# Reading back the routed rows: waiting for all row writes or only those that carry tokens, and which engine adds each token's two rows

**Profiler page.** How to read it: one execution, slowest core, us unless ns; L and a number is a source line. 1 busy time by engine, 2 the same in 40 slices (tenths; PEclk the granted TensorE clock), 3 DMA queues, 4 the chain that set the end, 5 groups by cost and what they waited for, 6 DMA issues and landing times.

```text
span 736.6 us, 15414 instructions
## 1 busy us (share of the span) xinstructions
PE 640.7 (87%) x5389; PEld 419.1 (57%) x5389; DVE 439.9 (60%) x1309; ACT 420.7 (57%) x749; POOL 302.3 (41%) x488
## 2 busy tenths in 40 slices
PE   4857899999999999999978876988894999999997
PEld 3623344444444444544535654666663899899993
DVE  2689786878787676868724478565770322222227
ACT  5320667666676767666665676776431555555550
POOL 4141423233432514231313357666570355444552
PEclk9957999999999999999989989899997999999999
DMA  8542233334343344332542401211136487877779
GB/s 179 180 158 86 89 107 118 123 109 138 108 144 97 127 135 145 120 103 74 178 137 91 137 26 55 88 51 46 45 100 185 125 228 222 225 231 215 232 206 321
DMA packets 85853, 100.97 MB, mean 137 GB/s; under 512 B 12960, under 2 KB 68040, under 8 KB 85680
## 3 DMA queue, kind: packets, MB, share of 16 engines
q1 hardware_dynamic: 76752, 87.19, 38.5%
q0 software_dynamic: 4544, 9.45, 3.6%
q10 hardware_dynamic: 4480, 3.35, 1.9%
HBM read 60.28 MB, written 37.57 MB: 133 GB/s over the span
## 4 chain that ended last, share of the span: by engine, by line
PE 50%; DVE 11%; DMA 11%; SPq 8%; issue 7%; POOL 6%; ACT 6%; POOLq 0%; ACTq 0%; DVEq 0%
PE ps_pv L1265 7%; PE ps_s L1440 7%; PE ps_r L1450 7%; DVE row_max L1637 4%; PE ps_r L1220 3%; DMA arena<-slots_d 3%; PE ps_pv L1336 3%; PE ps_r L1217 3%; PE ps_s L1328 3%; PE ps_s L1248 2%; PE ps_r L1358 2%; PE ps_s L1344 2%; PE ps_pv L1358 2%; DMA arena<-y_d 2%; PE ps_r L1195 2%
## 5 line engine op out<-in xcount | busy, mean ns | idle before, releaser
L1637 DVE TENSOR_REDUCE row_max<-ps_r 128x1 f32<-128x384 f32 (+3 forms) x384 | 206.9, 593 | 69.6 <-PE ps_r L1220 68.5
L970 ACT ACTIVATE arena<-ps_s 128x1024 f32<-128x1024 f32 (+1 forms) x192 | 159.1, 880 | 63.9 <-PE ps_s L1248 63.0
L1220 PE MATMUL ps_r<-arena 128*128 128x384 bf16 (+3 forms) x512 | 122.4, 311 | 0.0
L1217 PE MATMUL ps_r<-later_q,ident_b 128*128 128x128 bf16 (+1 forms) x384 | 93.1, 249 | 24.9 <-DVE row_max L1637 15.2
L941 POOL DMA_INDIRECT y_d<-arena,target x78 | 75.0, 961 | 96.2 <-DVE arena L1841 84.0
L1217 PEld LDWEIGHTS ps_r<-later_q,ident_b 128*128 128x128 bf16 x384 | 36.3, 98 | 87.9 <-DVE row_max L1637 41.3
L1265 PE MATMUL ps_pv<-arena 128*32 128x512 f32 (+3 forms) x1024 | 83.9, 446 | 0.1
L1837 DVE TENSOR_TENSOR arena<-ps_r,arena_early 128x256 f32<-128x256 f32 x39 | 16.6, 425 | 107.5 <-PE ps_r L1450 107.5
L895 POOL DMA_INDIRECT slots_d<-arena,slots x64 | 65.0, 1016 | 27.5 <-issue 17.7
L1248 PE MATMUL ps_s<-arena 51*128 51x256 bf16 (+3 forms) x512 | 60.7, 302 | 0.0
L1220 PEld LDWEIGHTS ps_r<-arena 128*128 128x128 bf16 x512 | 51.7, 101 | 13.9 <-issue 3.4
(11 more groups left out here) (239 smaller groups left out, 1124.8 us busy)
## 6 DMA issues: line engine op xcount, KB each, us to landing
arena<-in_ew SPq DMA_DIRECT2D x30, 514.0 KB
ctx_d<-ctx_raw SPq DMA_DIRECT2D x32, 256.0 KB, 3.6
arena<-q_d SPq DMA_DIRECT2D x64, 102.0 KB
arena<-k_d SPq DMA_DIRECT2D x64, 96.0 KB
arena<-slots_d SPq DMA_DIRECT2D x39, 132.0 KB, 3.1
arena_early<-in_ew SPq DMA_DIRECT2D x9, 514.0 KB
arena<-y_d SPq DMA_DIRECT2D x8, 512.0 KB, 6.4
q_d<-arena_early SPq DMA_DIRECT2D x8, 384.0 KB, 3.0
```

What stands on the lines that cost most here:

```text
L970: act.activation(dst, src, ACT.Exp, scale=SCALE).then_inc(exp_done, 1)
L1217: pe.matmul(diag, ident_b[:], later_q[:].unsqueeze(1).to_broadcast([P, len(js), P]), start=True, stop=False, skip_group_check=True)
L1220: mm = pe.matmul(bnk[:, k * keys:(k + 1) * keys], q_st[b % 2][:, g, j, i * P:(i + 1) * P], k_st[b % 2][:, g, j // 2, 0:keys], start=False, ...
L1637: dve.reduce_max(row_max[:, m % 2, js[0] % 2, j:j + len(js), i], src, AXIS.X).then_inc(max_taken, 1)
```

**Timings so far.**

| | before |
|---|---|
| time, median of 3 (lowest to highest) | 739.7 us (738.35 to 740.21) |
| the profiled execution: time, span | 738.35 us, 736.6 us |
| mean granted TensorE clock | 0.952 |
| busy: TensorE, VectorE, ScalarE, GpSimd | 87%, 60%, 57%, 41% |
| chain that ended last: TensorE, VectorE, DMA | 50%, 11%, 11% |
| HBM traffic | 60.28 MB read, 37.57 MB written |

**Task.**

```python
def layer(x, ...):                        # x: 8 x 512 x 128, f32
    ...
    x = x + ga * attention_block(h)       # 16 heads, causal, low-rank weights, MLP
    h = layernorm(x) * (1 + cb) + sb
    return x + gb * ffn(h)

def ffn(h):                               # 8 experts, two for each of the 4096 tokens
    normed = rms_norm(h) * norm_weight
    shared = relu(normed @ sw1 + sb1) @ sw2 + sb2
    flat = normed.reshape(-1, 128)
    scores, idx = top_k(sigmoid(flat @ router_w.T), 2)
    w = scores / (sum(scores, -1) + 1e-6)
    h = relu(einsum('td,edh->teh', flat, ew1) + eb1)       # edh: 8 x 128 x 512
    eo = einsum('teh,eho->teo', h, ew2) + eb2
    return shared + einsum('teo,te->to', eo, comb_of(w, idx))
```

**Change tried.** SyncE waits for the puts of all 39 tiles before it issues the reads of `y_d`, as constants; `map_puts`, its seven operations on VectorE, the four register loads of SyncE and its wait behind the reads are gone, and the last tile's loads stand in the common loop. The identity matmuls are gone as well: GpSimd, behind its last put, adds the two rows for batches 2 and 5 in place, and VectorE adds them for the other six.

```diff
--- before.py
+++ after.py
@@ -461,8 +461,6 @@
...
             biased, res = dead.take(HALVES, D), dead.take(BUF, HALVES, D)
             target = sb("target", [P, BUF, HALVES], U32, until=front)
-            put_f = sb("put_f", [P, BUF], until=front)
-            put_goal = sb("put_goal", [P, BUF], U32, until=front)
             dead.at = 2 * B * NT * ROW
             got = dead.take(B, NT, 2, D)
...
@@ -473,18 +471,12 @@
...
             x_l2_done, res_ready, bias_added = sem("x_l2_done"), sem("res_ready"), sem("bias_added")
             got_in = [sem(f"got_in{k}") for k in range(4)]
-            mixed, pair_summed, stored, mapped = sem("mixed"), sem("pair_summed"), sem("stored"), sem("mapped")
+            mixed, pool_mixed, stored, mapped = sem("mixed"), sem("pool_mixed"), sem("stored"), sem("mapped")
             slots_r = slots_d.rearrange("(t p c) w -> p t c w", p=P, c=HALVES)
             y_r = y_d[0:2 * B * S, :].rearrange("(b p n c) d -> p b n c d", p=P, n=NT, c=2)
 
-            BY_PE = (1, 2, 3, 5, 6, 7)
-            MIX_STEPS = [sum(2 if k in BY_PE else 3 for k in range(b)) for b in range(B + 1)]
-            PUT_LEAST = [16 * HALVES * len(range(k, 2 * B * S // SLOTS, BUF)) for k in range(BUF)]
-            PUT_MOST = [16 * HALVES * len(range(k, N_TILES, BUF)) for k in range(BUF)]
-
-            def pair_bank(b):
-                k = BY_PE.index(b)
-                return ps_s2[:, k, :] if k < 4 else (ps_m, ps_pv)[k - 4]
+            BY_POOL = (2, 5)
+            MIX_STEPS = [sum(2 if k in BY_POOL else 3 for k in range(b)) for b in range(B + 1)]
 
             def tok_bank(t):
...
@@ -728,21 +720,14 @@
...
                     for t in range(BUF):
                         load_slots(t)
-                    for t in range(BUF, N_TILES - 1):
+                    for t in range(BUF, N_TILES):
                         load_slots(t)
                         load_weights(t)
-                    sp.wait_ge(mapped, 3)
-                    goals = [sp.value_load(put_goal[0:1, k:k + 1], min_val=PUT_LEAST[k], max_val=PUT_MOST[k]) for k in range(BUF)]
-                    load_slots(N_TILES - 1)
-                    load_weights(N_TILES - 1)
-
                     for k in range(BUF):
-                        sp.wait_ge(put[k], goals[k])
+                        sp.wait_ge(put[k], 16 * HALVES * len(range(k, N_TILES, BUF)))
                     for b in range(B):
                         wait(sp, got_in[b % 4], 16 * (b // 4))
                         sp.dma_start(got[:, b], y_r[:, b]).then_inc(got_in[b % 4], 16)
-                    for k in range(BUF):
-                        sp.wait_ge(put[k], PUT_MOST[k])
 
                 @block.gpsimd
...
@@ -940,6 +925,9 @@
...
                             pool.indirect_dma_start(y_d[:], bass.IndirectOffsetOnAxis(
                                 ap=target[:, k, c:c + 1], axis=0), res[:, k, c, :], None).then_inc(put[k], 16)
+                    for b in BY_POOL:
+                        pool.wait_ge(got_in[b % 4], 16 * (b // 4 + 1))
+                        pool.tensor_tensor(got[:, b, :, 0], got[:, b, :, 0], got[:, b, :, 1], ALU.add).then_inc(pool_mixed, 1)
 
                 @block.scalar
...
@@ -1450,11 +1438,6 @@
...
                                                    x_w[k][:, FF + f * D:FF + (f + 1) * D], start=(f == 0), stop=(f == NF - 1))
                             mm.then_inc(x_l2_done, 1)
-                    for b in BY_PE:
-                        pe.wait_ge(got_in[b % 4], 16 * (b // 4 + 1))
-                        into = pair_bank(b).rearrange("p (i d) -> p i d", d=D)
-                        pe.matmul(into, ident[:], got[:, b, :, 0], start=True, stop=False)
-                        pe.matmul(into, ident[:], got[:, b, :, 1], start=False, stop=True).then_inc(pair_summed, 1)
 
                 @block.vector
...
@@ -1816,17 +1799,6 @@
...
                                 step(late_step)
 
-                    def map_puts():
-
-                        dve.wait_ge(mapped, 2)
-                        used = ends[:, (E - 1).bit_length() % 2, E // 2 + E - 1:E // 2 + E]
-                        chain(dve.tensor_tensor(n_ended[:], tile_no[:], used.to_broadcast([P, N_TILES]), ALU.is_lt))
-                        for k in range(BUF):
-                            chain(dve.tensor_reduce(put_f[:, k:k + 1], n_ended[:, k:N_TILES:BUF], AXIS.X, ALU.add))
-                        chain(dve.tensor_scalar(put_f[:], put_f[:], 16.0 * HALVES, None, ALU.mult))
-                        dve.tensor_copy(put_goal[:], put_f[:]).then_inc(mapped, 1)
-
-                    map_puts()
                     for t in range(N_TILES):
                         k, r = t % BUF, t % ROWS_DEEP
...
@@ -1841,16 +1813,14 @@
...
                     for b in range(B):
                         done = MIX_STEPS[b]
-                        if b in BY_PE:
-                            dve.wait_ge(pair_summed, BY_PE.index(b) + 1)
-                            pair = pair_bank(b).rearrange("p (i d) -> p i d", d=D)
+                        if b in BY_POOL:
+                            dve.wait_ge(pool_mixed, BY_POOL.index(b) + 1)
                         else:
                             dve.wait_ge(got_in[b % 4], 16 * (b // 4 + 1))
...
                             done += 1
                             dve.wait_ge(mixed, done)
-                            pair = got[:, b, :, 0]
-                        dve.tensor_tensor(got[:, b, :, 0], pair, gate_b[:, b:b + 1, :].to_broadcast([P, NT, D]), ALU.mult).then_inc(mixed, 1)
+                        dve.tensor_tensor(got[:, b, :, 0], got[:, b, :, 0], gate_b[:, b:b + 1, :].to_broadcast([P, NT, D]), ALU.mult).then_inc(mixed, 1)
                         dve.wait_ge(mixed, done + 1)
                         dve.tensor_tensor(got[:, b, :, 0], got[:, b, :, 0], h_sb[:, NT * b:NT * (b + 1), :], ALU.add).then_inc(mixed, 1)
 
```

**Effect.** New time over old: 1.0163, so slower.

The changed kernel takes 751.68 us in the median of four runs (746.2 to 752.59), the kernel before 739.33 us beside it (738.35 to 740.21): a ratio of 1.0163 with a 95% interval of 1.0132 to 1.0195. Run again later it took 755.25 us against 737.91 us, a ratio of 1.0214 (1.0155 to 1.0273). The change makes the kernel slower, by about 12 us or 1.6% in the first comparison.

What follows compares the result with a forecast made beforehand. TensorE paces the expert stage up to the last tiles, then a serial tail of put, landing, reads and VectorE's work follows. The sum was 739.7 + 13.2 - 1.0 + 2.3 = 754.2 us, range 750.5 to 757.5.

Steps and rivals of the forecast that it cites:

- The reads start 13.2 us later, less 1 us for undisturbed transfers: Before the y_d reads: waiting for the last tile's put (720.32 + 7.2 = 727.5) adds 13.2 us; earlier loads, separated transfers save 1.
- That shift goes to the end undiminished: Behind the first read: the sum carries the reads' 13.2 us delay, less 1.0 us, in full to VectorE's end.
- VectorE has 2.3 us more to do at the end: VectorE's final batches: 22 operations take 15.6 us against 13.3 before, GpSimd's additions being done in time; 2.3 us longer.
- Removing the count of used puts saves nothing: Expert stage: dropping map_puts saves nothing by itself, since VectorE waits for TensorE there.
- The strongest way to no loss: Tail: undisturbed tiles, puts and reads give back 15 us, time stays near 739 us; no difference had chance 0.02.

**Why the prediction was right, and which of its terms were mis-sized.**

The prediction was 754.2 us, between 750.5 and 757.5, and slower with a chance of 0.97; the kernel takes 751.68 us. The main cause of the loss is the one it named first: the reads of the expert rows wait for four tiles of spare rows that nobody reads. With the full wait put into the kernel before (its count of used puts and its register loads went with the old wait, and that alone changed little, as shown below) the kernel took 750.39 us against 736.96, a ratio of 1.0187 with an interval of 1.0152 to 1.0221, and the tail from the last tile's result at VectorE to VectorE's last operation grew from 13.65 to 25.59 us. With the wait for 35 tiles put back into the changed kernel that tail was 18.14 us instead of 26.82. So the wait costs 8.7 to 11.9 us of tail, depending on who adds the rows, out of the 13.2 us by which the whole change lengthens it.

Two words for what follows: the full wait is the wait for the puts of all 39 tiles, the short wait the one for the 35 tiles that carry tokens. The steps are counted here from the result of the 35th tile, the last one whose puts the kernel before waits for. It reached VectorE at 707.04 us before the change and at 705.44 us after it, and the change did not make that difference: in two kernels with the old count it came at 703.84 and 707.04 us, in the five without it at 705.44 to 710.99 us.

**The reads start 13.2 us later, less 1 us for undisturbed transfers: right in kind, 0.9 us too large.** The first read went out 18.67 us behind the 35th tile's result (724.11 - 705.44) instead of 7.34 us (714.38 - 707.04), which is 11.33 us later and not 12.2. The prediction took 7.2 us from a tile's result to its landed put, from a tile whose put landed 4.72 us after its issue while weights were being loaded; with the DMA engines quiet it landed 2.23 us after its issue. Of these 2.49 us only 1.43 reached the read, because the last put was issued 3.23 us behind its result instead of 2.48, after the puts of the tile before, and the read went out 0.46 us behind the landing instead of 0.14. The removed register loads gave 0.5 us: from the result of the 35th tile to that of the last it took 13.28 and 13.22 us in two kernels with them, and 12.76 or 12.77 us in the five without.

**That shift goes to the end undiminished: this step failed.** The sum let everything behind the first read move with it. Counted from the 35th tile, VectorE took up the first batch only 8.05 us later (22.20 us behind it against 14.15), 3.28 us less than the reads, for two reasons. One is that the first read was quicker: VectorE began 3.53 us after its issue, while in the kernel before the first batch landed 5.04 us after it (the fifth read, which waits for it, went out at 719.42, the first at 714.38). The later wait need not be what made it quicker, since with the wait for 35 tiles put back into the changed kernel the first read took 3.3 us as well. The other is that before the change the batch then lay there for 1.77 us, since VectorE was not through with its tiles: in all three kernels with the short wait the batches begin 0.87 or 0.88 us behind the last tile's result, though their reads had gone out 5.4 to 6.2 us before that result. The prediction took 720.6 us, when the second batch landed, for the start of VectorE's work, and did not ask what held that start.

**VectorE has 2.3 us more to do at the end: right in kind, half the size.** From the first batch to the end it took 17.38 us instead of 12.78, that is 4.6 us more. The prediction set 15.6 against 13.3 us. The 13.3 were counted from the landing of the second batch, 0.5 us ahead of the first operation. The 15.6 let GpSimd's two additions cost nothing and be done before VectorE came to those batches, and that failed: VectorE stood 1.15 us waiting for the first, and one of its operations took 1.75 us instead of 0.69 beside the second. It waited for none of the second four reads, as forecast. The help cost more than it saved: with VectorE adding all eight batches itself, the same stretch took 16.52 us for 24 operations, 0.86 us less than with 22 operations and GpSimd's help. In the kernel with the short wait by computed counts and GpSimd's additions one VectorE operation took 3.14 us while the two additions ran. The Trainium skill, page "SBUF — State Buffer", section "SBUF: two separate sides", says that a VectorE operation with two SBUF inputs and a GpSimd operation that reads SBUF share a pair of ports under an exclusive lock, so that the one that starts first blocks the other for its whole length. The traces agree in the lengths: operations of 0.69 us are stretched by 1.06, 1.23 and 0.98 us beside one addition of 1.26 to 1.28 us and by 2.45 us beside two that took 2.48 us. They do not show plainly that the first to start wins: in both kernels with the short wait and GpSimd's additions, one stretched operation of VectorE is recorded 0.09 or 0.10 us ahead of the addition beside it.

**What taking the additions from TensorE costs depends on the wait, which the prediction did not see.** With the short wait the swap lengthens the tail by 4.7 us (18.38 against 13.65), with the full wait only by 1.2 us (26.82 against 25.59). That 1.2 us is GpSimd's help: with VectorE adding all eight batches under the full wait the tail was 25.53 us, no longer than with TensorE's additions. TensorE works on tiles until the batches come under the short wait, and its identity matmuls run at the granted clock 1.00, the 2.4 GHz level, 1.02 us a pair. Under the full wait it stands idle for 10.54 us, the granted clock is 0.50, the 1.2 GHz level, when the second batch lands, and the first pairs take 2.07 and 1.92 us. With unused matmuls keeping the clock at 1.00 until the additions began, all of them together took 10.46 instead of 12.74 us. So the full wait also spoils 2.3 us of what TensorE's additions had saved. The other 1.2 us of the difference seem to be the landing: under the full wait the second batch landed 1.5 us behind the moment VectorE took up the first (730.74 against 729.27), before it was there 0.5 us ahead of it (720.65 against 721.19); that part was read from the traces and not tried by itself.

**Removing the count of used puts saves nothing: right.** In the changed kernel with the short wait, waiting for 35 tiles by a constant, without the counting and the register loads, gave a tail of 18.14 us and a time of 743.85 us; with them it was 18.38 us and 743.64 us.

The terms missed in opposite directions. The start of the batches came 4.15 us less late than the 12.2 us forecast, 0.87 of it in the start of the reads and 3.28 behind it, and VectorE's stretch grew by 2.3 us more than forecast. The 14.5 us forecast become 14.5 - 4.15 + 2.3 = 12.65 us, near the 12.35 us between the two medians. That the forecast fell inside its range is in part luck: with the first miss alone the time would have been 739.7 + 14.5 - 4.15 = 750.05 us, under the range.

In the later comparisons the time rose by more than the tail: by 13.4 us with the full wait alone (tail 11.9 us longer), by 6.7 and 6.9 us in the two kernels with the short wait and the changed additions (4.7 and 4.5 us), and by 17.3 us in the changed kernel run again (12.9 us). The kernel before was not traced beside them, so where these 1.5 to 4.4 us arise stays open.

The strongest way to no loss, that collisions had stretched the old tail by far more, holds in part: the last awaited put landed 2.5 us faster and the first read 1.5 us faster, 4.0 us together, against the 15 us it needed.

**What to carry to other kernels.**

Before a wait is widened or narrowed, look for what holds the waiting data's user. Here reads that went out 11.9 us earlier, counted from the last tile's result, let the work on them begin only 8.6 us earlier, since the engine that needs the data was still busy; and a wait for "everything written" costs the tail of everything, also of what nobody reads. Price an offloaded operation with its neighbours: GpSimd took two of VectorE's 24 operations and the stretch grew from 16.52 to 17.38 us. And look at the granted clock behind a new wait: TensorE's pair of matmuls, 1.02 us while it was kept busy, took 2.07 us behind 10.54 us of idling.

**What the runs showed of the hardware that was not expected.**

- GpSimd's 1.26 us addition and VectorE's operation on two SBUF tensors hold each other up: VectorE's grows from 0.69 to 1.75 us beside one addition (in both traces of the changed kernel), to 1.92 and 1.67 us beside one each with the wait for 35 tiles by a constant, to 3.14 us beside two with the short wait by computed counts, and the addition itself took 1.79 us when VectorE's operation had begun 0.02 us ahead of it.
- The last put landed 2.23 us after its issue with the DMA engines quiet, and 4.72 us after it while the last tile's rows and weights (132 and 514 KB) were being loaded. The first 512 KB read took 3.1 to 3.5 us in the traces with the full wait; with the short wait it took 5.0 us in the kernel before, 4.5 us in the changed kernel with the old wait and its counts and 3.3 us in the one with the wait for 35 tiles by a constant, so this gain is not the same in every execution.
- Four register loads on SyncE and their use held back the last tile's loads by about 2.6 us: in the kernel before, the load of the last tile's rows was issued 3.66 us after the load ahead of it (708.76 against 705.10), in the changed kernel 1.11 us after it (704.51 against 703.40). With the register loads put back into the changed kernel it was 3.63 us.
- The moment of the last tile's result differs by 6.7 us over eight traces (717.06 to 723.75), and nearly all of that is there when the first tile's result reaches VectorE: 574.0 us in one trace (the changed kernel with the old wait and its counts), 580.0 in another (the changed kernel run again). It is there even earlier: the first write into `slots_d` begins at 431.2 and 440.2 us in these two. Here are the tile results of these two kernels, with the first and the last start:

```profile
L1831 DVE TENSOR_TENSOR arena<-ps_r,arena_early x39: 424/425/425, 574.0 to 717.1; 128x256 f32<-128x256 f32 x39
```

```profile
L1809 DVE TENSOR_TENSOR arena<-ps_r,arena_early x39: 424/425/426, 580.0 to 723.8; 128x256 f32<-128x256 f32 x39
```

What makes that difference ahead of the tiles stays open; it is as large as the smaller effects here, which were therefore read from the tails and not from the times.
